# One block for self- and cross-attention, and a last output projection in four pieces

**Profiler page.** The page is one execution under the profiler, slowest core; times in us unless marked ns, Lnnn a source line. Parts: engine busy times, 40 slices in busy tenths (PEclk is TensorE's granted clock), DMA queues, the critical chain, the costliest instruction groups (busy, mean ns, idle before and its releaser), DMA issues. The chain is left out here.

```text
span 1444.7 us, 22221 instructions
## 1 busy us (share of the span) xinstructions
PE 1301.5 (90%) x7473; PEld 1034.2 (72%) x7473; DVE 837.1 (58%) x1770; ACT 710.3 (49%) x1590; POOL 378.7 (26%) x487
## 2 busy tenths in 40 slices
PE   5899999999999758999999997989999999899970
PEld 4666776767666447888888886777888887788850
DVE  6777677677767466675767656693333333233327
ACT  4788578578857624453544533313333333333324
POOL 0234223234222310000101000101554554465530
PEclk9999999999999879999999998999999999999995
DMA  5311211211110045577777574336979998986548
GB/s 189 117 52 45 74 62 70 73 46 58 68 45 1 1 151 187 197 262 261 245 244 247 203 261 172 150 121 223 289 194 326 234 257 272 280 217 116 108 70 333
DMA packets 91067, 235.59 MB, mean 163 GB/s; under 512 B 10632, under 2 KB 47500, under 8 KB 86224
## 3 DMA queue, kind: packets, MB, share of 16 engines
q1 hardware_dynamic: 73120, 188.96, 36.6%
q0 software_dynamic: 17840, 45.22, 15.0%
HBM read 146.20 MB, written 87.95 MB: 162 GB/s over the span
## 5 line engine op out<-in xcount | busy, mean ns | idle before, releaser
L2024 PE MATMUL e_both_ps<-e_w,e_x_t 128*128 x948 | 240.6, 402 | 0.0
L2024 PEld LDWEIGHTS e_both_ps<-e_w,e_x_t 128*128 128x128 f32 x948 | 172.5, 189 | 35.9
L513 PE MATMUL proj_ps<-wqkv,x_sp 128*128 128x384 f32 x768 | 172.4, 354 | 10.7 <-DVE wqkv L381 10.6
L1890 POOL DMA_INDIRECT acc_rows<-e_y,token_row x79 | 125.1, 1584 | 171.6 <-DMA acc_rows<-e_y,token_row 96.2
L1203 PE MATMUL c_score_ps<-ct,x_t 128*128 128x402 f32 x768 | 159.7, 362 | 0.0
L1226 PE MATMUL c_out_ps<-cr,weigh_t 128*128 128x512 f32 (+1 forms) x624 | 149.9, 397 | 1.4 <-DVE weigh_t L1033 1.4
L1203 PEld LDWEIGHTS c_score_ps<-ct,x_t 128*128 128x128 f32 x768 | 142.0, 196 | 5.6 <-issue 4.3
L264 POOL TENSOR_SCALAR_AFFINE_SELECT p_t<-p_t 128x128 f32<-128x128 f32 x256 | 87.3, 353 | 219.3 <-ACT p_t L358 215.4
L1959 DVE TENSOR_TENSOR e_x_t<-e_turn_ps,e_x_t 128x512 fp32r<-128x512 f32 x79 | 54.6, 692 | 152.0 <-ACT e_x_t L1921 152.0
L513 PEld LDWEIGHTS proj_ps<-wqkv,x_sp 128*128 128x128 f32 x768 | 130.8, 193 | 12.4 <-issue 11.0
L1226 PEld LDWEIGHTS c_out_ps<-cr,weigh_t 128*128 128x128 f32 (+1 forms) x624 | 115.8, 188 | 28.8 <-issue 1.7
(11 more groups left out here) (232 smaller groups left out, 2255.2 us busy)
## 6 DMA issues: line engine op xcount, KB each, us to landing
e_w<-w_split SPq DMA_DIRECT2D x15, 3072.0 KB, 12.9
w_split<-c_piece SPq DMA_DIRECT2D x96, 384.0 KB, 3.9
c_piece<-w_experts SPq DMA_DIRECT2D x96, 192.0 KB, 4.1
raw<-ctxT SPq DMA_DIRECT2D x16, 800.5 KB, 4.3
w_split<-rows SPq DMA_DIRECT2D x24, 512.0 KB, 3.4
raw<-ctx_rows SPq DMA_DIRECT2D x16, 768.0 KB, 4.8
acc_rows<-rows SPq DMA_DIRECT2D x8, 1024.0 KB, 8.5
rows<-w_experts SPq DMA_DIRECT2D x24, 256.0 KB, 2.6
```

Source lines behind the costliest of these rows:

```text
L513: mm = nc.tensor.matmul(proj_ps[:, tt, 0:GW], x_sp[:, xs, c, tt * P:(tt + 1) * P], wqkv[:, ws, c, hg * GW:(hg + 1) * GW], start=(c == 0 an ...
L1890: nc.gpsimd.indirect_dma_start(acc[m % 2], bass.IndirectOffsetOnAxis(ap=token_row[:, 1, m:m + 1], axis=0), y[:, m % YB, :], None, compute_ ...
L2024: mm = nc.tensor.matmul(both_ps[:, m % 2, :], x_t[:, m % 2, xs, c * P:(c + 1) * P], weights(slot, ws, c * GU, (c + 1) * GU), start=(c == 0 ...
```

**Timings so far.**

| | before |
|---|---|
| median of 3 runs | 1449.95 us |
| lowest, highest | 1443.52, 1451.45 us |
| the profiled execution, and its span | 1446.43 us, 1444.7 us |
| TensorE (PE) busy | 1301.5 us, 90% |
| VectorE (DVE) busy | 837.1 us, 58% |
| ScalarE (ACT) busy | 710.3 us, 49% |
| GpSimd (POOL) busy | 378.7 us, 26% |

**Task.**

```python
x = _layernorm(x + self_attention(x, Wq, Wk, Wv, Wo))      # 16 heads of 32, rope, causal; ends in out @ Wo.T
scores = einsum('bsd,bmd->bsm', x, ctx) * D ** -0.5         # ctx: (4, 1601, 512), a mask over its rows
x = _layernorm(x + softmax(where(mask, scores, -1e30)) @ ctx)
x = _layernorm(x + routed_experts(x) + shared_expert(x))    # 16 experts, 4 of them for each token
```

**Modification.** Both attentions are put into one block. `self_attention` returns three functions and three waits: `last_heads` (the last group's scaling and split), `last_rows` (one tile of the last output projection), `last_residual` (one tile's residual), and the counts at which the inputs are read, the last heads turned and all residuals added. `cross_attention` calls them between its own first steps. The order of the allocations is changed so that the context's first buffers lie on those that self-attention is done with first, and the waits stand in the places of the block's end. The rest of the long diff is indentation, and `project_out`, `add_residual`, `finish_out`, `hi_out` and `lo_out` moved up, with a tile's number as argument instead of a loop inside. The core of it, with the block's indentation left out:

```diff
@@ self_attention: allocations
-        wo = sb("wo", [P, 2, HG, D], F32R)
         cos_t = sb("cos_t", [P, TT, GW - QK])
...
         qk_sp = sb("qk_sp", [P, 2, TT, GH, 3, HD], F32R)
+        wo = sb("wo", [P, 2, HG, D], F32R)
@@ self_attention: last lines of pool, act, dve, pe
-                lo_out(NG - 1, HG - 1)
-                hi_out(NG - 1, HG - 1)
-                finish_out(NG - 1)
-                add_residual(B - 1)
-                project_out(B - 1)
+        def last_heads(dve, act, pool):
+            if dve:
+                finish_out(dve, NG - 1)
+            if act:
+                hi_out(act, NG - 1, HG - 1)
+            if pool:
+                lo_out(pool, NG - 1, HG - 1)
+        def last_rows(pe, tt):
+            project_out(pe, B - 1, tt)
+        def last_residual(dve, tt):
+            add_residual(dve, B - 1, tt)
+    inputs_read, heads_turned, attended = (projected, NG * TT), (turned, NG * 2 * GH), (res_added, NT)
+    return last_heads, last_rows, last_residual, inputs_read, heads_turned, attended
@@ cross_attention: allocations
         ct = sb("ct", [P, 2, DC, MP], F32R)
-        cr = sb("cr", [P, 2, MC, D], F32R)
...
+        weigh = sb("weigh", [P, MP])
+        cr = sb("cr", [P, 2, MC, D], F32R)
+        piece = sb("c_piece", [P, NB, 2, PIECE], F32R)
+        weigh_t = sb("weigh_t", [P, 2, MC, P], F32R)
@@ sync
-                load(0, 0)
+            sp.wait_ge(*inputs_read)
+            for n in range(RING):
+                load_next(0, n)
                 sp.wait_ge(consts, 3)
                 sp.dma_start(mask_u8[:, 0:M], mask[0]).then_inc(mask_in, 16)
-                for n in range(1, RING):
+            for n in range(RING, DC + RING - 1):
                     load_next(0, n)
+            sp.wait_ge(*attended)
                 for g in range(NB):
                     fetch(g)
-                for n in range(RING, DC + RING):
-                    load_next(0, n)
+            load_next(0, DC + RING - 1)
@@ gpsimd (its three memsets go to vector)
+            last_heads(None, None, pool)
...
+                else:
+                    pool.wait_ge(normed, TT)
@@ scalar
-                root(act, 0)
-                act.wait_ge(zeroed, 4)
+            last_heads(None, act, None)
+            for b in range(B - 1):
+                root(act, b)
                 hi_context(0, 0)
...
-                for b in range(1, B):
-                    root(act, b)
                 exponentials(0)
+            act.wait_ge(*attended)
+            act.wait_ge(zeroed, 4)
                 for n in range(NT - 1):
                     tile(n)
+                if n == TT - 2:
+                    root(act, B - 1)
@@ vector
-                aggregate(dve, 0)
+            dve.wait_ge(*heads_turned)
...
+            for b in range(B - 1):
+                aggregate(dve, b)
...
                 find_any(0)
-                dve.wait_ge(zeroed, 4)
+            last_heads(dve, None, None)
                 normalise(dve, 0)
...
-                for b in range(1, B):
-                    aggregate(dve, b)
+            last_residual(dve, 0)
+            last_residual(dve, 1)
                 normalise(dve, 1)
                 maximum(0)
+            last_residual(dve, 2)
+            last_residual(dve, 3)
+            for part in range(2):
+                nc.vector.memset(cr[:, part, MC - 1, :].bitcast(F32), 0.0).then_inc(zeroed, 1)
+            aggregate(dve, B - 1)
@@ tensor
+                if first == 0 and n == 0:
+                    pe.wait_ge(*attended)
...
-                pe.wait_ge(consts, 3)
+            last_rows(pe, 0)
                 turn(("x", 0))
+            last_rows(pe, 1)
                 turn(("x", 1))
+            pe.wait_ge(consts, 3)
+            pe.wait_ge(zeroed, 2)
                 scores(0, ((), (), (), ()))
+            last_rows(pe, 2)
+            last_rows(pe, 3)
@@ decoder_block
-        self_attention(nc, sem, rows, xT, x, wqkvT, woT, rope, w_experts, w_split, split_steps, x1_norm[0], ident)
...
+        with nc.Block() as block:
+            ends = self_attention(nc, block, sem, rows, xT, x, wqkvT, woT, rope, w_experts, w_split, split_steps,
+                                  x1_norm[0], ident)
```

More of the change, by code:

```diff
@@ L71, with self_attention @@
 PASSES = ((0, 0), (0, 1), (1, 0))
-def self_attention(nc, sem, rows, xT, x, wqkvT, woT, rope, w_experts, w_split, split_steps, gather_x1, ident):
+def self_attention(nc, block, sem, rows, xT, x, wqkvT, woT, rope, w_experts, w_split, split_steps, gather_x1, ident):
     with ExitStack() as ctx:
@@ L136, in row_place @@
             return score_ps[:, n % 3, :] if n % 3 < 2 else den_ps[:, :]
-        assert HG == TT
+        assert HG == TT == 4
         p_at = [sum(TT - j for j in range(kc)) * P for kc in range(TT)]
@@ L179, in twice, with project_out @@
             return src.unsqueeze(2).broadcast_to([P, TT * GH, 2, HD])
+        def project_out(pe, b, tt):
+            if tt == 0:
+                pe.wait_ge(o_lo, b * HG + HG)
+            if tt == 0 and b == 0:
+                pe.wait_ge(w_lo, DC + 1)
+            if tt == 0 and b == B - 1:
+                pe.wait_ge(inv_kept, NG)
+            if tt == 1 and b < B - 1:
+                pe.wait_ge(row_exped, (b + 1) * HG * NS + NS)
+            if tt >= 2:
+                pe.wait_ge(res_added, b * TT + tt - 1)
+            for c in range(HG):
+                for n, (os, ws) in enumerate(PASSES):
+                    mm = nc.tensor.matmul((o_ps, den_ps)[tt % 2][:, :], o_sp[:, os, c, tt * P:(tt + 1) * P],
+                                          wo[:, ws, c, :], start=(c == 0 and n == 0),
+                                          stop=(c == HG - 1 and n == 2))
+            mm.then_inc(out_proj, 1)
@@ new lines, in add_residual, with finish_out @@
+        def add_residual(dve, b, tt):
+            if tt == 0:
+                dve.wait_ge(rows_in, 16 if b < B - 1 else 32)
+            dve.wait_ge(out_proj, b * TT + tt + 1)
+            row = rows[:, b * TT + tt, :]
+            nc.vector.tensor_tensor(row, (o_ps, den_ps)[tt % 2][:, :], row, ALU.add).then_inc(res_added, 1)
+            dve.wait_ge(res_added, b * TT + tt + 1)
+            gather_x1(b * TT + tt)
+        def finish_out(dve, g):
+            dve.wait_ge(summed, g + 1)
+            dve.wait_ge(inv_kept, g + 1)
+            nc.vector.tensor_tensor(o_f[:, :], o_ps[:, :], o_f[:, :], ALU.mult).then_inc(o_scaled, 1)
@@ new lines, in _, with in_memory, fetch, store @@
+        @block.sync
+        def _(sp):
+            for c in range(DC):
+                sp.dma_start(x_raw[:, c, :], xT[0, :, c, :]).then_inc(chunk_in[c], 16)
+                sp.dma_start(w_places(c)[0], wqkvT[:, c, :]).then_inc(chunk_in[c], 16)
+            sp.dma_start(cos_t[:, :, :], rope[0]).then_inc(tables_in, 16)
+            sp.dma_start(sin_t[:, :, :], rope[1]).then_inc(tables_in, 16)
+            sp.dma_start(wo_places()[0], woT).then_inc(wo_in, 16)
+            def in_memory(k):
+                expert, at = k // (WE // FIRST_PIECE), k % (WE // FIRST_PIECE) * FIRST_PIECE
+                return w_experts[1 + expert, :, at:at + FIRST_PIECE], w_split[expert, :, :, at:at + FIRST_PIECE]
+            def fetch(k):
+                if k >= NF:
+                    sp.wait_ge(piece_out[k % NF], 16 * (k // NF))
+                sp.dma_start(piece_place(k, 1), in_memory(k)[0]).then_inc(piece_in[k % NF], 16)
+            def store(k):
+                sp.wait_ge(piece_lo, k + 1)
+                at = k % NF * 2 * FIRST_PIECE
+                sp.dma_start(in_memory(k)[1], spare[:, at:at + 2 * FIRST_PIECE].rearrange("p (a n) -> p a n", a=2)
+                             ).then_inc(piece_out[k % NF], 16)
+            def load_x(b):
+                sp.wait_ge(x_lo, b * TT)
+                sp.dma_start(x_raw[:, :, :], xT[b]).then_inc(x_in, 16)
+            load_x(1)
+            sp.wait_ge(w_lo, DC + 1)
+            for k in range(NF):
+                fetch(k)
+            sp.dma_start(rows[:, 0:NT - TT, :], x[:, 0:NT - TT, :]).then_inc(rows_in, 16)
+            for g in FIRST_GROUPS:
+                if g % HG == 0 and g // HG + 1 < B:
+                    load_x(g // HG + 1)
+                for k in pieces_of(g):
+                    store(k)
+                    if k + NF < n_pieces:
+                        fetch(k + NF)
+            assert (B - 2) * HG in FIRST_GROUPS
+            for slot in range(NF):
+                sp.wait_ge(piece_out[slot], 16 * len(FIRST_GROUPS))
+            sp.dma_start(rows[:, NT - TT:NT, :], x[:, NT - TT:NT, :]).then_inc(rows_in, 16)
@@ new lines, in _, with lo_x, lo_q, hide_later @@
+        @block.gpsimd
+        def _(pool):
+            nc.gpsimd.memset(ident[:, :], 1.0).then_inc(const_pool, 1)
+            nc.gpsimd.memset(ident_b[:, :], 1.0).then_inc(const_pool, 1)
+            nc.gpsimd.memset(mask_qk[:, :], 0.0).then_inc(const_pool, 1)
+            pool.wait_ge(const_pool, 3)
+            for m in (ident, ident_b):
```

(334 more changed lines are left out.)

1130 lines of the change are left out of this document (413 added, 717 removed).

**After the run.** The edit saved 1.6% of the run time.

| | before | after |
|---|---|---|
| median | 1448.99 us (4 runs, 1443.52 to 1451.45) | 1425.45 us (4 runs, 1423.51 to 1427.53) |
| ratio, 95% interval | | 0.984, 0.9817 to 0.9863 |
| profiled execution, span | 1446.43, 1444.7 us | 1426.88, 1425.2 us |
| TensorE busy | 1301.5 us, 90% | 1296.4 us, 91% |

A forecast was written before the change was run, and what follows sets the result against it. The prediction took TensorE to bound the kernel, its idle time at the hand-over being dead time for all; recovered waits and restarts, less 1 to 3 us given back, summed to about -19 us: 1431 us, range 1422 to 1440.

The forecast's parts named there:

- a gain of 19: Whole kernel, from the hand-over between the attentions: the terms sum to about -19 us, and the gain should travel to the end.
- the 13.05, 1.7 and 3.9 us of idle time: TensorE's waits at the hand-over, about 18.7 us: nearly all of the 13 and most of the other 5.6 recovered.
- up to 2 us for work that no longer restarts after a wait: Second tile's mask matmuls (1.52 us before) and scores behind them: running without the restart is worth up to 2 us.
- 1 to 3 us at the first readout: First readout, at 565.18 before: context row chunks still wait for the last residual, giving back 1 to 3 us.
- The row load queued behind six weight fetches: One load of the context's row chunks now queues there; part of the 1 to 3 us given back at first readout.
- The prediction's rival: Throttle grants one tenth less through the following 500 us: about 50 lost, 19 gained, 1481 us; any slower end 0.02.

**Why the prediction was right, and where its terms were off.**

**Main cause.** TensorE stood idle for 18.7 of the 59.4 us from the start of the last output projection to the first readout of cross-attention; with the change it stands for 2.0 of 39.3, since the context is loaded and the first rows are normalised ahead of the last projection's end, and pieces of that projection fill the waits that are left. That this order of the hand-over from one attention to the other is the cause was shown by putting the old order back inside the one block: 1448.47 us against 1448.67 before, and again 59.4 us. The prediction, 1431 us from a gain of 19, held: 1425.45 and, measured again, 1428.86 us, with 20.1 us won in that stretch.

**The waits.** The prediction took the 13.05, 1.7 and 3.9 us of idle time before the first transposes, the first scores and the second tile's mask as recovered. All three went. What fills them was told apart by taking it back. With the last projection in one go, 6.1 of the 20.1 us are lost. With the context's loads put late as well, 7.0 more; with the first normalisation put late instead, 6.4 more. So by this stretch the early start of loads and normalisation is about two thirds of the gain, in nearly equal shares, and the four pieces up to a third. The shares are rough: loads and normalisation were not put late together, each edit also moved where the mask bias of the next paragraph runs, and by the medians the pieces are worth 2.9 or 6.3 us, as one takes the second or the first set of runs of the changed kernel.

**The collision.** Not seen in the prediction: part of the 13 us was no dependence. GpSimd's mask bias and VectorE's short normalisation steps got into each other's way. Moving the bias alone behind the normalisation, in the kernel before, took 3.4 us off (1445.26 us against 1448.67), and the wait of 13.05 us fell to 9.27, a 128x4 step from 3.98 us to 0.15. The Trainium skill, SBUF — State Buffer, section "SBUF: two separate sides", has it that VectorE in certain modes and GpSimd take turns at one pair of ports, whole instructions at a time; the trace agrees: the 128x4 step of 3.98 us ended at 530.30, when the bias of 5.64 us ended (530.28).

**The clock.** The prediction counted up to 2 us for work that no longer restarts after a wait, and meant the second tile's mask and the scores behind it. In all it was 3.4 us: TensorE's busy time in the stretch fell from 40.65 to 37.29 us, as the mean granted clock of the stretch rose from 0.77 to 0.92. The part that was counted came out at 2.4 us: the mask matmuls fell from 1.52 to 0.86, and the twelve score matmuls behind them from 4.21 to 2.49. The 4.21 us stand in this row of the kernel before:

```profile
552.72 4.21 PE L1203 MATMUL c_score_ps<-ct,x_t 128*128 128x402 f32 x12
```

Left out was the same loss behind the 13 us pause: the first 48 score matmuls took 10.78 us and now take 9.23, and the eight transposes ahead of them took 1.94 and now take 0.60 twice. So this is the term that was mis-sized, and the one that a second estimate missed as well: with the first normalisation late the clock cost more (3.7 us) than the wait (2.8 us).

**What was given back.** The prediction expected 1 to 3 us at the first readout, since the context's rows wait for the last residual. The trace has a wait of 1.93 us before one transpose there, and a clock of 0.76 behind it, in which 24 score matmuls take 6.45 us; at full clock they took 2.46 a dozen in the kernel before. With these 1.5 us this is 3.4 us, a little more than was expected. ScalarE splits the first rows from 532.56 us on, right behind the last residual and two memsets after it. The row load queued behind six weight fetches made ScalarE wait 4.21 us, until 540.60, but TensorE has no wait there.

**The way to a slower end.** The prediction's rival was a throttle that takes one tenth off the clock through the rest, for 1481 us. It did not come: the granted clock over the whole run rose from 0.957 to 0.963. Its 50 us were also reckoned short: it counted 500 us, but some 880 us follow the first readout.

**What stays open.** The medians differ by 23.5 us in one set of runs and by 19.8 in the other, the hand-over by 20.1. In the trace cross-attention behind the first readout is another 1.8 us shorter (328.3 to 326.5), and the last stage 2.4 us longer (551.2 to 553.6); the latter also varies between executions of one kernel (553.6 and 552.8 us). The shorter cross-attention does not come from the new order: with the old order put back inside the one block it was 326.0 us. It belongs to the one block or to the new buffer places, whose share in the total the runs do not resolve.

**What to carry to other kernels.**

Where one stage hands over to the next, list the engine that bounds both and every stretch in which it has no work; loads, table switches and normalisations that depend on an early part of the old stage can be issued under its last part, and pieces of the old stage's own last product can fill the short waits of the new. Count a pause of the matrix engine as its idle time plus the slower work behind it: here 16.7 us of waits carried 3.4 us of clock. A short step that takes some microseconds in the trace is a reason to see what another engine does beside it.

**What the runs showed of the hardware that was not expected.**

- A 128x4 step of VectorE took 3.98 us beside a GpSimd instruction of 5.64 us, and 0.15 us without it. A 128x1601 subtraction of two SBUF tiles took 5.17 us beside one of 7.03 us, and 1.82 us without.
- TensorE's granted clock was 1.00 from 543.0 to 546.4 us in the kernel before and 0.57, near its lower level of 1.2 GHz (half), in the stretch behind a wait of 3.9 us in which TensorE had done nothing; in the same place without the wait it was 1.00. Shorter waits went both ways: behind one of 1.93 us in the changed kernel the clock was 0.76 over the next 7 us, behind one of 1.95 us in the kernel with the projection in one go it stayed at 1.00.
- The 624 readout matmuls took 149.9 us in the two kernels with two blocks (the one before, and the one with the bias moved alone), and 146.6 us in all five kernels with one block, whatever the order of the hand-over. The one block and the new buffer places come together in those; which of the two it is was not tried.
